# A graph layer on one core: the column tiles moved to later groups, turned further behind their copies

**Profiler page.** How to read it: one execution, slowest core, us unless ns; L and a number is a source line. 1 busy time by engine, 2 the same in 40 slices (tenths; PEclk the granted TensorE clock), 3 DMA queues, 4 the chain that set the end, 5 groups by cost and what they waited for, 6 DMA issues and landing times.

```text
span 2076.0 us, 49754 instructions
## 1 busy us (share of the span) xinstructions
PE 1248.3 (60%) x7975; PEld 1152.2 (55%) x7975; DVE 1224.7 (59%) x7041; ACT 1190.8 (57%) x8670; POOL 1412.3 (68%) x1508
## 2 busy tenths in 40 slices
PE   2486766646655566566555674656556655566467
PEld 1475666545654565455555564556455655565456
DVE  6963165656556566665665556655656555656563
ACT  5733255755656547566565575664655756647563
POOL 7777777767667667676676676766766667667670
PEclk9998888877787788777877887778877877788778
DMA  9636544333333333333333333333433333333331
GB/s 340 213 106 178 159 124 121 109 104 108 105 105 114 99 104 109 106 108 104 106 114 97 110 105 103 111 104 104 113 101 113 99 106 116 97 105 109 104 107 31
DMA packets 114705, 242.46 MB, mean 117 GB/s; under 512 B 30295, under 2 KB 64866, under 8 KB 114448
## 3 DMA queue, kind: packets, MB, share of 16 engines
q0 software_dynamic: 71312, 194.78, 32.8%
q1 hardware_dynamic: 41876, 39.06, 5.9%
q10 hardware_dynamic: 1260, 6.40, 0.8%
HBM read 227.31 MB, written 12.81 MB: 116 GB/s over the span
## 4 chain that ended last, share of the span: by engine, by line
PE 32%; DVE 28%; issue 18%; DVEq 10%; POOL 6%; ACT 4%; DMA 1%; ACTq 0%; SPq 0%; POOLq 0%
PE p_sum L709 23%; DVE early L1270 17%; DVEq L1262 8%; POOL gath L590 5%; PE p_out L659 5%; DVE typ_comp L1134 3%; DVE here L1148 2%; DVE acc L1253 2%; PE p_out L731 2%; ACT early L945 1%; PE p_out L652 1%; DMA early<-h_table 1%; PE p_out L650 1%; DVE y_nt L1080 1%; DVE typ_is L1129 1%
## 5 line engine op out<-in xcount | busy, mean ns | idle before, releaser
L590 POOL DMA_INDIRECT gath<-h_table,src_now x1420 | 1346.4, 948 | 601.9 <-issue 419.5
L709 PE MATMUL p_sum<-M,gath 128*128 128x128 f32 x6400 | 902.9, 310 | 195.0 <-DVE M L1158 75.9
L709 PEld LDWEIGHTS p_sum<-M,gath 128*128 128x128 f32 x6400 | 885.4, 225 | 218.5 <-issue 100.6
L945 ACT COPY early<-hT 128x2 f32 x8064 | 787.4, 191 | 318.3 <-issue 318.3
L1270 DVE TENSOR_TENSOR early<-hT,p_wide 128x2 f32<-128x2 f32 x5376 | 433.9, 154 | 290.2 <-issue 290.2
L731 PE MATMUL p_out<-ident,early 128*128 128x128 f32 x210 | 57.1, 391 | 561.2 <-DVE early L1270 451.0
L731 PEld LDWEIGHTS p_out<-ident,early 128*128 128x128 f32 x210 | 32.5, 192 | 573.5 <-issue 571.4
L1253 DVE TENSOR_TENSOR acc<-acc,p_sum 128x256 f32 x269 | 112.6, 418 | 394.5 <-PE p_sum L709 388.4
L1158 DVE TENSOR_TENSOR M<-here,p_wide 128x768 f32<-128x768 f32 x269 | 256.5, 954 | 9.2
L659 PE MATMUL p_out<-basis_sb,acc 128*128 128x256 f32 (+1 forms) x784 | 182.4, 387 | 0.6 <-DVE acc L1253 0.6
L659 PEld LDWEIGHTS p_out<-basis_sb,acc 128*128 128x128 f32 (+1 forms) x784 | 152.6, 195 | 23.1 <-DVE acc L1253 0.8
(11 more groups left out here) (111 smaller groups left out, 617.9 us busy)
## 6 DMA issues: line engine op xcount, KB each, us to landing
gath<-h_table SPq DMA_DIRECT2D x2688, 1.0 KB
gath<-h_table,src_now POOLq DMA_INDIRECT x1420, 2.8
hT<-in_x SPq DMA_DIRECT2D x8, 768.0 KB, 10.5
h_table<-hT ACTq DMA_DIRECT2D x8, 768.0 KB, 7.5
x_nt<-in_x SPq DMA_DIRECT2D x48, 128.0 KB
h_nt<-h_table SPq DMA_DIRECT2D x48, 128.0 KB
early<-h_table SPq DMA_DIRECT2D x48, 128.0 KB, 3.4
out<-y_nt SPq DMA_DIRECT2D x48, 128.0 KB, 1.9
```

The costliest lines, as they stand in the source:

```text
L590: pool.indirect_dma_start(to, None, table, bass.IndirectOffsetOnAxis(ap=index, axis=0)).then_inc(semaphore, 16)
L709: last = nc.tensor.matmul(p_sum[j % MS][:, half * P:(half + 1) * P], rows_at(s, j)[:, t, half * P:(half + 1) * P], M[:, j % MS, t, :, :].r ...
L945: done = nc.scalar.copy(gT[i][:, :, e:e + 1], hT[:, :, bass.ds(at[k], 1)])
```

**Timings so far.**

| what | before |
|---|---|
| time, median of 3 (lowest to highest) | 2076.41 us (2073.70 to 2078.95) |
| the profiled execution's own time | 2077.86 us |
| its span | 2076.0 us |
| TensorE matmul busy | 1248.3 us (60%) |
| VectorE busy | 1224.7 us (59%) |
| ScalarE busy | 1190.8 us (57%) |
| GpSimd busy | 1412.3 us (68%) |
| mean granted clock of TensorE | 0.803 |

**Computes.**

```python
h = relu(layernorm(x))                      # 6250 x 256
W = einsum('rb,bio->rio', comp, basis)      # 8 relations, 4 bases
msgs = einsum('ni,rio->nro', h, W)[src, edge_type]   # 206250 edges, sorted by dst
agg = segment_sum(msgs, dst, 6250)
g = gelu(agg + h @ loop_w + h_bias + h)
out = x + layernorm(g) * ln_gamma + ln_beta
```

**Change tried.** The five column tiles sit in other groups: (7, 4), (7, 5), (9, 5), (10, 4), (10, 5) in place of (5, 4), (5, 5), (8, 4), (9, 5), (10, 5). The turns stand ahead of groups 6, 8 and 10 in place of 4, 7, 8 and 10, and the last one turns two tiles. VectorE's step j still copies chunk j. It now loads the list of that chunk into registers before the flush, and chunk 0 is copied wholly before the flush.

```diff
-    COL_TILES = ((5, GT - 2), (5, GT - 1), (8, GT - 2), (9, GT - 1), (10, GT - 1))
+    COL_TILES = ((7, GT - 2), (7, GT - 1), (9, GT - 1), (10, GT - 2), (10, GT - 1))
...
+    DVE_STEPS = tuple((n,) for n in range(8))
...
-    TURNS = ((4, (0, 1)), (7, (2,)), (8, (3,)), (10, (4,)))
+    TURNS = ((6, (0, 1)), (8, (2,)), (10, (3, 4)))
...
-            def copy_columns(s, n):
+            def load_list(s, n):
 
                 if n == 0:
                     hold(dve, s_colsd, (s - COL0) * (16 * len(DVE_TILES)) + 16 * len(DVE_TILES))
-                i, c = DVE_CHUNKS[n]
                 _, at = nc.values_load_multi_w_load_instructions(
                     col_dve[0:1, n * LOADS:(n + 1) * LOADS], engines=[mybir.EngineType.DVE], min_val=0, max_val=N - 1,
                     skip_runtime_bounds_check_because="the copy that uses it checks its own bounds")
+                return at
+
+            def copy_columns(n, at):
+
+                i, c = DVE_CHUNKS[n]
                 for k in range(LOADS):
...
+                    chunks = DVE_STEPS[j] if with_columns(s) and j < len(DVE_STEPS) else ()
+                    listed = load_list(s, chunks[0]) if chunks else None
+                    if chunks and j == 0:
+                        copy_columns(chunks[0], listed)
                     if not first:
                         flush(s, j, off[j])
...
-                    if with_columns(s) and j < NDC:
-                        copy_columns(s, j)
+                    if chunks and j:
+                        copy_columns(chunks[0], listed)
+                    for n in chunks[1:] if listed is not None else ():
+                        copy_columns(n, load_list(s, n))
```

**Estimate beforehand.** The round was put at 76.2 us, between GpSimd's floor (75 us) and ScalarE's loop (about 76 us): 7.4 us x 21 rounds = 155 us less, 1921 us, 8 times in 10 between 1892 and 1970.

**Outcome.** New time over old: 0.9112, so faster.

| | before | after |
|---|---|---|
| time, median of 4 | 2077.50 us | 1892.29 us (1891.12 to 1893.97) |
| after / before, 95% interval | | 0.9112 [0.9096, 0.9127] |
| span of the profiled execution | 2076.0 us | 1892.2 us |
| one round of the loop | 83.63 us | 74.61 us |
| VectorE busy | 1224.7 us | 1191.2 us |

The account below looks back on a forecast made before the run.

Parts of the forecast that it names:

- the two turns: TensorE's turns right after VectorE's copy of the chunk they need: 22 us idle a round, to go with three steps' distance.
- the 7.4 of the sum: Whole loop: round falls from 83.6 to 76.2 us, 7.4 us less in each of 21 rounds, 155 us in all.
- TensorE's idle time doesn't come back whole: TensorE's 22 us a round of waits for VectorE's copies go, but three engines close behind limit the gain.
- GpSimd as a floor of 75 us a round, 1890 us: GpSimd's 60 gathers at 1.25 us each make 75 us a round, capping the gain at 186 us, at 1890.
- GpSimd's wait, 8.8 us a round: GpSimd waits 8.8 us a round for TensorE to give its buffers back; taken as the cap on the gain.
- ScalarE's loop, put at 76 us: ScalarE's waits for statistics (4.9) and node tile sums (3.5) mostly vanish: 83.6 - 7.5 = about 76 us a round.
- ScalarE's last chunk as what the round ends on: Round's end: last turn still stands behind ScalarE's last chunk, so ScalarE's 9.1 us wait before the shift stays near 8 to 9.
- VectorE as freed, at 74 to 75 us a round: VectorE gains its waits behind the turns; list load and first chunk run while it would wait for the shift: 74 to 75 us.
- The second tile in the last turn: Last turn, now two tiles wide: in the strongest opposing case the second tile adds some 0.7 us a round.
- the strongest case against the change: ScalarE's chunks, last turn, group 10 and shift set the round; freed waits reappear at the last turn: 2090 us; slower 0.03.

**Why the prediction was right, and where its sum was off.**

**Main cause.** Before, TensorE turned each of VectorE's two column tiles in the step right after its last chunk. VectorE then had to wait for the turn and for the group behind it, and this delay ran on to ScalarE and back to GpSimd's buffers. One such meeting in the kernel before (start us, us, engine, line and operation, idle time and releaser):

```profile
716.38 2.54 DVE L1270 TENSOR_TENSOR early<-hT,p_wide 128x2 f32<-128x2 f32 x32 [1.25 <-issue]
719.31 1.09 PE L731 MATMUL p_out<-ident,early 128*128 128x128 f32 x4 [11.10 <-DVE early L1270]
720.19 4.91 PE L709 MATMUL p_sum<-M,gath 128*128 128x128 f32 x24
720.55 0.69 DVE L1280 COPY gath<-p_out 128x512 f32<-128x512 f32 x1 [1.63 <-PE p_out L731]
725.24 0.42 DVE L1253 TENSOR_TENSOR acc<-acc,p_sum 128x256 f32 x1 [2.75 <-PE p_sum L709]
```

TensorE stood idle 11.1 us for VectorE's chunk, and VectorE then 1.63 us for the turn and 2.75 us for the group. Three steps' distance ends it. With the turns alone put back into the changed kernel the round took 79.70 us in place of 74.61; with the new groups and turns alone put into the kernel before, the time fell from 2076.5 to 1904.0 us, against 1892.3 with the whole change, so that VectorE's new order brought only some 12 us on top. The prediction had named the two turns as the cause, and the direction and the range held: 1892.3 us measured, 1921 forecast, 1892 to 1970 as the range. That it held by 0.3 us is luck, as the runs of the changed kernel themselves lie between 1891.1 and 1894.0. The gain was 9.0 us a round, not the 7.4 of the sum.

**TensorE's idle time doesn't come back whole: right.** It was idle 22 us a round for VectorE's columns, and the round fell by 9.0. With the first turn alone put back TensorE idled 12.8 us a round and the round grew by 1.9.

**GpSimd as a floor of 75 us a round, 1890 us: close to the measured time, but not what set it.** The two figures don't go together: 83.6 - 75.0 = 8.6 us a round would end at some 1896 us; the 1890 came from GpSimd's wait, 8.8 us a round. The round measured is 74.61 us, below this floor. GpSimd issues its gathers ahead of their use and lives on that lead, 0.4 us a round over 21 rounds; in a longer loop it would run out. With 49 in place of 60 gathers a round, GpSimd had 11.5 us to spare and the round stayed 74.61 us; with half a chunk of ScalarE's copies (1.56 us) left out as well it fell by 1.38 us. So the loop over ScalarE and VectorE set it. The closeness of 1892 to 1890 is therefore no sign that GpSimd set the time. The Trainium skill, in "Perfetto Trace Analysis", section "Identifying the Most-Contended Engine", has one take the engine of highest occupancy as the bottleneck and work on it first. By busy share that is GpSimd (74%), but the measurement decides, and it speaks against that rule here: taking 18% of its gathers away moved the time by 0.2%.

**The step that failed: ScalarE's loop, put at 76 us and measured at 74.6.** The sum took 7.5 of ScalarE's 17.5 us of waits away (9.1 ahead of the shift, 4.9 for statistics, 3.5 for node sums) and left its occupied time as it was, 83.6 - 17.5 = 66.1 us. In fact its waits still come to 11.2 + 2.8 = 14.0 us, more than the 10 us I had left it, and its occupied time (all that is no such wait) fell to 74.6 - 14.0 = 60.6 us, by 5.5 us. The timeline of ScalarE shows why. A part of the second half of a round, before (start us, us, engine, line and operation, idle time and releaser):

```profile
733.84 0.42 ACT L826 ACTIVATE z_nt<-z_nt 128x256 f32<-128x256 f32 x1 [2.38 <-DVE z_nt L1058]
735.97 3.12 ACT L945 COPY early<-hT 128x2 f32 x32 [1.71 <-issue]
...
740.53 0.30 ACT L830 ACTIVATE rstd_nt<-mv_nt,eps_sb 128x1 f32<-128x1 f32 x1
742.65 3.12 ACT L945 COPY early<-hT 128x2 f32 x32 [1.82 <-issue]
```

And the same instructions after:

```profile
693.01 1.28 ACT L827 ACT_TABLE_LOAD   x1
694.31 0.42 ACT L827 ACTIVATE z_nt<-z_nt 128x256 f32<-128x256 f32 x1
694.70 3.12 ACT L946 COPY early<-hT 128x2 f32 x32
697.84 1.28 ACT L831 ACT_TABLE_LOAD   x1
699.14 0.29 ACT L831 ACTIVATE rstd_nt<-mv_nt,eps_sb 128x1 f32<-128x1 f32 x1
699.34 3.10 ACT L946 COPY early<-hT 128x2 f32 x32
```

Where ScalarE had to wait for its input, the chunk behind the activation began 1.7 to 1.8 us later, as the list was still to be loaded into registers. Where the input is there in time, the chunk begins at once, and the load has run beside the 1.28 us table load. The loads themselves are in the traces, as a TENSOR_LOAD on ScalarE's sequencer. The one behind the activation at 733.84 us of the kernel before:

```profile
L937 ACTq TENSOR_LOAD <-dstT x1: 1973/1973/1973, 733.8 to 733.8; - x1
```

And the one behind the activation at 694.31 us of the kernel after:

```profile
L938 ACTq TENSOR_LOAD <-dstT x1: 1965/1965/1965, 692.6 to 692.6; - x1
```

The load takes 1.97 us either way. Before, it starts when the activation has got its input; after, it starts 1.7 us ahead of the activation and is over before the chunk. Before, the second of these inputs was late by only 0.1 us, and that was enough. Three of the four activations in a round changed over. The idle time with no releaser ahead of ScalarE's copies is the measure: 210.3 us in 14.1 rounds of the kernel before, 161.0 in 15.8 of the one after, 14.9 and 10.2 us a round. That is 4.7 of the 5.5 us; the other 0.8 us stays open. I had read a wait as worth its own length; it was worth that and the load that it held back. That the load waited for the same input as the activation is read from the traces, and was not tested by a run of its own. The Trainium skill's "Perfetto Trace Analysis", section "Sequencer Loop", has the sequencer push engine instructions into a queue, where they wait, and execute control instructions itself. The load of after, which ran ahead of an activation that had its input, agrees with that; the load of before does not, as it did not start in the 2.38 us in which the activation waited, and there the measurement decides.

**ScalarE's last chunk as what the round ends on: wrong.** The prediction had ScalarE's wait ahead of the shift stay near 8 to 9 us, because the last turn follows that chunk. It rose to 11.2. The timeline of the kernel after, at the end of a round:

```profile
713.84 0.29 ACT L831 ACTIVATE rstd_nt<-mv_nt,eps_sb 128x1 f32<-128x1 f32 x1
714.16 0.16 DVE L1071 RECIPROCAL rstd_nt<-rstd_nt 128x1 f32<-128x1 f32 x1 [2.10 <-ACT rstd_nt L831]
...
717.63 1.09 PE L732 MATMUL p_out<-ident,early 128*128 128x128 f32 x4 [4.31 <-ACT early L946]
...
722.60 0.69 DVE L1285 COPY gath<-p_out 128x512 f32<-128x512 f32 x1 [0.16 <-issue]
...
728.76 1.91 ACT L915 COPY acc<-acc 128x2048 f32<-128x2048 f32 x1 [10.82 <-DVE acc L1254]
```

The turn is done at 718.7 us, and VectorE fetches its rows only at 722.6. It got away from ScalarE's statistics at 714.2 and had the coefficients of the next superstep to make first. So the loop leaves ScalarE at the statistics of the second node tile, not at its last chunk. The prediction had VectorE as freed, at 74 to 75 us a round, and did not see that it would now wait for ScalarE there (72.5 us in the window, 4.6 us a round).

**The second tile in the last turn** was part of the strongest case against the change, at 0.7 us a round. It adds 1.09 - 0.66 = 0.4 us to the turn, and that off the path, since VectorE fetches the rows only 3.9 us after the turn is done.

**What to carry to other kernels.**

Where a producer and a consumer meet in a loop, put the consumer some steps behind the producer, and expect back what the other engines have to spare, not the idle time that vanishes: 9 of 22 us a round here. To find the limit behind the one removed, sum each engine's occupied time, but subtract the register loads that a wait pushes out into the open, 4.7 us a round here. An engine without any gap need not be the limit; taking some of its work away and looking at the round tells it in one run.

**What the runs showed of the hardware.**

Group 10 sits on the chain that sets the round, and TensorE is slow in it. The granted clock in stretches of the kernel after (stretch, its length, busy us and instructions of PE, PEld, DVE, ACT and POOL, then granted clock, DMA share, GB/s):

```profile
686.80:689.60 2.80, 2.80 (x27) 2.68 (x25) 1.36 (x3) 1.90 (x21) 1.89 (x3) 1.00 0.35 101
705.80:713.20 7.40, 7.40 (x48) 7.33 (x48) 6.04 (x43) 4.20 (x34) 5.67 (x6) 0.73 0.54 159
723.80:728.20 4.40, 4.40 (x26) 4.40 (x27) 0.00 (x0) 0.00 (x0) 3.36 (x4) 0.65 0.62 187
1096.30:1101.80 5.50, 5.50 (x26) 5.50 (x27) 0.00 (x0) 0.00 (x0) 4.28 (x5) 0.50 0.60 172
```

At the upper level (1.00, that is 2.4 GHz) 24 matmuls take some 2.8 us. Group 10 took 5.5 us at 1096 us, at the lower level (0.50, that is 1.2 GHz), and 4.5 us at 723.8 us, with a granted clock of 0.65, a mix of both levels. In the second case TensorE had stood idle for 4.3 us, turned two tiles, and stood idle for 5.0 us before; at 1096 us it was 4.5 us, the two tiles, and 5.2 us. Groups 8 and 9 at 705.8 us, behind 8.1 us of idling, were granted 0.73. So the group behind a long wait of TensorE was slow, by 1.7 to 2.7 us for group 10. For group 10 this is no part of the gain: in the kernel before, the same group at 770.4 us was granted 0.50 as well, and its flush came 5.6 us after its first matmul. No run here took the clock apart from the rest.
